# Two schedules in a fused block: side phases and copies of the convolution, order of work and copies of the rope stage

**Profiler page.** How to read it: one execution, slowest core, us unless ns; L and a number is a source line. 1 busy time by engine, 2 the same in 40 slices (tenths; PEclk the granted TensorE clock), 3 DMA queues, 4 the chain that set the end, 5 groups by cost and what they waited for, 6 DMA issues and landing times.

```text
span 1516.9 us, 27018 instructions
## 1 busy us (share of the span) xinstructions
PE 1366.9 (90%) x10138; PEld 1053.2 (69%) x10138; DVE 934.9 (62%) x2299; ACT 772.3 (51%) x2000; POOL 374.8 (25%) x402
## 2 busy tenths in 40 slices
PE   5998999899989997789999999999899999899974
PEld 4777778686868686567766766767667677667652
DVE  3346353635544564789677777776685786686633
ACT  3342433324241421477667476677576676676731
POOL 1113122203121320423222312332232232223000
PEclk8799999999999999799999999999999999999995
DMA  6510000000000000201101101111011011001000
GB/s 182 81 49 29 1 1 2 0 1 1 1 1 1 1 2 0 84 29 57 43 36 43 50 35 40 39 63 50 15 57 43 29 57 57 29 36 49 16 0 14
DMA packets 38480, 50.20 MB, mean 33 GB/s; under 512 B 7696, under 2 KB 19792, under 8 KB 37968
## 3 DMA queue, kind: packets, MB, share of 16 engines
q1 hardware_dynamic: 36736, 47.16, 9.5%
q10 hardware_dynamic: 1616, 1.32, 0.3%
HBM read 10.70 MB, written 4.19 MB: 10 GB/s over the span
## 4 chain that ended last, share of the span: by engine, by line
PE 33%; DVE 13%; ACT 9%; issue 3%; POOL 2%; DMA 0%; SPq 0%; DVEq 0%; POOLq 0%; PEldq 0%
PE bank L1643 7%; PE bank L1595 6%; PE bank L1625 6%; ACT r_prob L1709 4%; DVE r_ntop L1819 4%; PE bank L1669 4%; PE bank L1578 3%; PE bank L1574 2%; DVE r_by_cos L1810 2%; ACT r_probT L1725 1%; DVE r_kT L1801 1%; ACT r_straight L1700 1%; POOL r_crossed L1756 1%; DVE r_xn L224 1%; ACT r_ctxT L1720 1%
## 5 line engine op out<-in xcount | busy, mean ns | idle before, releaser
L1709 ACT ACTIVATE r_prob<-bank,r_ntop 128x512 f32<-128x512 f32 (+3 forms) x512 | 264.4, 526 | 260.7 <-DVE r_ntop L1819 259.2
L1819 DVE TENSOR_REDUCE r_ntop<-bank 128x1 f32<-128x512 f32 (+3 forms) x512 | 220.5, 482 | 55.6 <-PE bank L1603 54.7
L1756 POOL TENSOR_TENSOR r_crossed<-r_crossed,rope_sb 128x512 f32<-128x512 f32 x128 | 174.6, 1367 | 215.3 <-DMA r_crossed<-r_straight 215.0
L1595 PE MATMUL bank<-r_kT,r_qT 64*128 64x256 f32 (+1 forms) x1536 | 196.0, 374 | 29.5 <-ACT r_prob L1709 29.4
L1625 PE MATMUL bank<-ident,r_prob 128*128 128x128 f32 x1280 | 188.5, 283 | 9.2 <-DVE r_probT L1839 5.6
L1595 PEld LDWEIGHTS bank<-r_kT,r_qT 64*128 64x128 f32 x1536 | 128.3, 191 | 68.9 <-issue 62.3
L1625 PEld LDWEIGHTS bank<-ident,r_prob 128*128 128x128 f32 x1280 | 143.0, 142 | 41.8 <-issue 17.6
L1643 PE MATMUL bank<-r_probT,r_vals 128*64 128x512 f32 (+3 forms) x1024 | 151.7, 438 | 0.0
L1180 ACT ACTIVATE prob<-shifted 128x392 f32<-128x392 f32 x64 | 34.5, 539 | 209.8 <-DVE shifted L1325 209.8
L1340 DVE COPY z<-bank 128x512 f32<-128x512 f32 x128 | 81.4, 678 | 96.5 <-PE bank L1009 96.5
L1256 POOL TENSOR_TENSOR prob<-prob,inv 128x392 f32<-128x392 f32 x64 | 54.4, 850 | 348.8 <-DVE inv L1332 348.8
(11 more groups left out here) (245 smaller groups left out, 2366.0 us busy)
## 6 DMA issues: line engine op xcount, KB each, us to landing
r_crossed<-r_straight SPq DMA_DIRECT2D x256, 128.0 KB, 2.0
wqkv_sb<-in_L_attn_a_w_qkv_dram SPq DMA_DIRECT2D x1, 1536.0 KB, 7.8
wide<-in_L_attn_b_wqkv_dram SPq DMA_DIRECT2D x3, 512.0 KB, 3.5
out_dram<-x SPq DMA_DIRECT2D x6, 256.0 KB, 2.8
unmixed<-cmat SPq DMA_DIRECT2D x8, 128.0 KB, 3.1
wide<-unmixed SPq DMA_DIRECT2D x1, 1024.0 KB, 4.9
mixed<-wide SPq DMA_DIRECT2D x1, 1024.0 KB, 4.5
cmat<-mixed SPq DMA_DIRECT2D x8, 128.0 KB, 6.0
```

The lines of the kernel that those rows point to most:

```text
L1595: nc.tensor.matmul(dst[e][:, at + lo:at + hi], qT[rows[e], p, t * P:(t + 1) * P], kT[rows[e], p, lo:hi], start=(at + lo == 0), stop=False, ...
L1709: ins = nc.scalar.activation(prob[:, p % 2, e, OFF[t]:OFF[t] + w], SB[sring.slot((p, n, e))][:, at:at + w], ACT.Exp, bias=ntop[:, p % 2, e ...
L1756: nc.gpsimd.tensor_tensor(crossed[:, g % C, :], crossed[:, g % C, :], rope_sb[:, 1, :], ALU.mult)\
L1819: ins = nc.vector.tensor_reduce(ntop[:, p % 2, e, t:t + 1], SB[sring.slot((p, n, e))][:, at:at + w], AX_X, ALU.max, negate=True)
```

**Timings so far.**

| | before |
|---|---|
| time, median of 3 runs | 1517.89 us |
| profiled execution: its time, its span | 1518.67 us, 1516.9 us |
| TensorE (PE) busy | 1366.9 us, 90% |
| VectorE (DVE) busy | 934.9 us, 62% |
| ScalarE (ACT) busy | 772.3 us, 51% |
| GpSimd (POOL) busy | 374.8 us, 25% |
| mean granted TensorE clock | 0.956 of full speed |

**Computes.**

```python
x = x + attn_a(layernorm(x))   # each row of 16 tokens sees the rows up to two back; heads mixed by w_th
x = x + ffn(layernorm(x))      # tokens routed by top 8 of 64 slots, GRU cell, slot attention
x = x + attn_b(layernorm(x))   # rotary embedding, causal softmax over 512 tokens
x = x + ffn(layernorm(x))

# attn_a, the core ("convolution" in the kernel)
sim  = einsum('bhnid,bhnjd->bhnij', qw, kw)             # 16 queries, 5*16 + 1 keys, masked
attn = einsum('gh,bhnij->bgnij', w_th, softmax(sim))
out  = einsum('bhnij,bhnjd->bhnid', attn, vw) ... @ w_out + b_out

# attn_b, the core ("rope" in the kernel)
logits = einsum('bqhd,bkhd->bhqk', rope(q) / 8, rope(k)) + causal
ctx    = einsum('bhqk,bkhd->bqhd', softmax(logits), v)
out    = ctx @ wo
```

**Patch.** In the convolution, the phases of the side work are placed at other steps (the first four now all in the batch ahead); the sixteen products u of the next batch fall as 2, 6 and 8 on steps 8, 9 and 10 instead of 5, 5 and 6; TensorE makes y behind the transposes instead of ahead of them; and of the two copies of z in a step, ScalarE makes the one for `bl` = 1. In the rope stage all copies of transposed probabilities run on ScalarE (one in five was VectorE's), and a step has its first side phase and the transposes of the inverse sums ("r") ahead of the first transposes of probabilities ("t0"), and its second side phase ahead of the second projection ("q1").

```diff
-            U_BESIDE = {GROUPS: range(0, 5), GROUPS + 1: range(5, 10), GROUPS + 2: range(10, H)}
+            U_BESIDE = {GROUPS + 0: range(0, 2), GROUPS + 1: range(2, 8), GROUPS + 2: range(8, 16)}
...
-            SIDE = {(0, 8): 0, (0, 9): 1, (0, 10): 2, (1, 0): 3, (1, 1.5): 4, (1, 1): 5, (1, 2): 6, (1, 3): 7, (1, 4): 8,
-                    (1, 5): 9, (1, 6): 10, (1, 7): 11, (1, 8): 12, (1, 9): 13, (1, 10): 14, (1, 11): 15,
-                    **{(2, s + (0.5 if m else 0)): 16 + 2 * s + 1 - m for s in range(TILES) for m in range(2)}}
+            SIDE = {(0, 8.5): 0, (0, 8): 1, (0, 11.5): 2, (0, 11): 3, (1, 0.5): 4, (1, 0): 5, (1, 1.5): 6, (1, 1): 7,
+                    (1, 2): 8, (1, 3.5): 9, (1, 5.5): 10, (1, 8.5): 11, (1, 8): 12, (1, 9.5): 13, (1, 10.5): 14, (1, 11): 15,
+                    (2, 0.5): 16, (2, 0): 17, (2, 1.5): 18, (2, 1): 19, (2, 2.5): 20, (2, 2): 21, (2, 3.5): 22, (2, 3): 23}
...
+            def tokens(g, bl):
+
+                return z[:, :, 1 + GROUP * g * QROW:1 + GROUP * (g + 1) * QROW]\
+                    .rearrange("p h (r b q) -> p r b h q", r=2, b=2)[:, :, bl, :, :]
+
+            def z_bank(key):
+
+                return bank[ZB[zring.slot(key)]][:, :].rearrange("p (r h q) -> p r h q", r=2, q=QROW)
...
-                        if before is not None:
-                            pe_y(pe, before, s)
                         conv_side(pe, ffn_pe, prep_pe, it, s + 0.5)
...
                             pe_probT(pe, it, s - PT_LAG)
+                        if before is not None:
+                            pe_y(pe, before, s)
                         if 0 <= s - Z_LAG < GROUPS:
...
+                    def keep_z(it, g):
+                        key = ("z", g, 1)
+                        zring.wait_full(act, key, it)
+                        zring.free(nc.scalar.activation(tokens(g, 1), z_bank(key), ACT.Copy), key)
...
                                 keep_probT(it, s - PT_LAG)
+                            if 0 <= s - Z_LAG < GROUPS:
+                                keep_z(it, s - Z_LAG)
...
-                        for bl in range(2):
-                            key = ("z", g, bl)
-                            zring.wait_full(dve, key, it)
-                            zring.free(nc.vector.tensor_copy(
-                                tokens[:, :, bl, :, :],
-                                bank[ZB[zring.slot(key)]][:, :].rearrange("p (r h q) -> p r h q", r=2, q=QROW)), key)
+                        key = ("z", g, 0)
+                        zring.wait_full(dve, key, it)
+                        zring.free(nc.vector.tensor_copy(tokens(g, 0), z_bank(key)), key)
...
-            T_ON_ACT = [True, True, True, False, True]
+            T_ON_ACT = [True, True, True, True, True]
...
-            STEP = ["x", "s0", "t0", "q0", "r", "f0", "s1", "t1", "t2", "q1", "f1", "v", "s2", "q2", "t3", "t4"]
+            STEP = ["x", "s0", "f0", "r", "t0", "q0", "s1", "t1", "t2", "f1", "q1", "v", "s2", "q2", "t3", "t4"]
```

More of the change, by code:

```diff
@@ L1334, in keep_z @@
                     def keep_z(it, g):
-                        tokens = z[:, :, 1 + GROUP * g * QROW:1 + GROUP * (g + 1) * QROW]\
-                            .rearrange("p h (r b q) -> p r b h q", r=2, b=2)
-                        for bl in range(2):
-                            key = ("z", g, bl)
-                            zring.wait_full(dve, key, it)
-                            zring.free(nc.vector.tensor_copy(
-                                tokens[:, :, bl, :, :],
-                                bank[ZB[zring.slot(key)]][:, :].rearrange("p (r h q) -> p r h q", r=2, q=QROW)), key)
+                        key = ("z", g, 0)
+                        zring.wait_full(dve, key, it)
+                        zring.free(nc.vector.tensor_copy(tokens(g, 0), z_bank(key)), key)
                     def residual(it, n):
```

**Effect.** The edit saved 3.3% of the run time.

| | before | after |
|---|---|---|
| time, median | 1517.89 us (1517.56 to 1518.11, 4 runs) | 1466.15 us (1464.01 to 1474.51, 4 runs) |
| ratio | | 0.967, 95% interval 0.963 to 0.971 |
| profiled execution: time, span | 1518.67 us, 1516.9 us | 1464.01 us, 1462.2 us |
| mean granted TensorE clock | 0.956 | 0.966 |

In 25 further runs, beside the experiments, the kernel before took 1510.6 to 1526.2 us, at mean clocks of 0.964 to 0.951: single runs of this program differ by several us with the clock that they are granted.

The account below looks back on a forecast made before the run. The prediction took TensorE to bound both stages, with only its idle time to win: 1517.9 us less 10 for the convolution and 3 for the rope stage gives 1505 us, between 1486 and 1523, with 0.70 for faster by over 0.2%.

Parts of the forecast that it names:

- 10 us for the convolution: Convolution: the forecast's sum for this stage, 10 us less, mainly from TensorE's shorter wait for the copies of z.
- Most of the wait of 17.6 us for the copies of z goes: Convolution: ScalarE takes the second z copy, so most of TensorE's 17.6 us wait goes, but not all reaches the end.
- Other placement of side phases and of u is worth a few us either way: Convolution: earlier side phases and u's products spread as 2, 6 and 8 could be worth a few us either way.
- TensorE bounds both stages, its work stays the same, and only idle time can be won: Both stages: no TensorE work is removed; winnable idle time is some 45 us in the convolution, 47 in the rope stage.
- 3 us for the rope stage, from relief of VectorE: Rope stage: one copy per step leaves VectorE, shortening the wait for row maxima; sum 3 us less.
- The way to the other side: Rope stage: score banks held 0.2 us longer in 64 steps add 13 us, convolution gives 5; 1526 us; chance of slower 0.21.

**Why the prediction was wrong.**

The main cause of the outcome: in the kernel before TensorE was idle for 49.1 us of the convolution, 17.6 of them for the copies of z, 12.9 for the copies of the transposed probabilities and 5.2 between side phases. The new lists (`SIDE`, where the side phases stand, and `U_BESIDE`, where the products u do), the second copy of z on ScalarE and the new place of y (behind the transposes) brought the idle time to 22.6 us, and fewer stretches ran at a fallen clock. The convolution's part alone took the kernel from 1517.9 to 1481.3 us; of 35.3 us in its traces, 26.5 were idle time and 8.8 the same work done faster.

- **10 us for the convolution.** This is the step that failed: it measured 35.3 us in traces whose starts were equally slow. Only the wait for z had a price in the sum; a second wait of 12.9 us, for the copies of the transposes, had none, and neither had the new place of y. Of the 26.5 us of idle time that went, 10.8 were the wait for z, 8.4 the second wait and 5.2 waits between side phases.
- **Most of the wait of 17.6 us for the copies of z goes.** Right: with this copy moved alone it fell to 5.9 us and TensorE's idle time by 10.5; the kernel took 1509.0 us, 9 less. ScalarE's longer queue was also seen, in TensorE's waits for two other copies of ScalarE: 13.9 us instead of 12.9, and 4.1 instead of 3.2.
- **Other placement of side phases and of u is worth a few us either way.** Wrong in size. The lists alone gave 10 us (1507.7 us) and took the transposes' wait for their copied bank from 12.9 to 4.9 us. Two gaps of 3.14 us in it came from phase 8, GpSimd's subtraction of 1.9 us and ScalarE's exponential after it, at a step in which ScalarE's copy was needed at once. At step 2, beside the 3.8 us of y, ScalarE's wait cost TensorE nothing. How much is due to the spread of u was not separated; the waits for u's copies hardly moved (3.2 to 2.9 us).
- **The place of y had no term.** It took 7.0 us of idle time on top of lists and copy, mostly two waits between side phases that follow each other, and about 7 us of time in executions at a like clock.
- **TensorE bounds both stages, its work stays the same, and only idle time can be won.** The first two held: 10138 products before and after. The last did not. TensorE's busy time fell too, by 22.1 us over the profiled span. About 9.6 of them were the luck of the profiled execution: the same convolution program was busy for 489.3 us in one run and 498.9 in another, with 123 against 78 products from 60 to 75 us, at clocks of 1.00 and 0.56. The Trainium skill, page "TensorE: Matmul & The Clock Gate", section "What's actually happening", says that the number of slow products at a kernel's start changes from run to run; these two executions differ in the same way, 60 us into the span. Another 8.8 us went with the change. The clock falls stand beside gaps: after one of 3.14 us the eight products of z took 2.08 us instead of 1.13. But with the lists alone, behind six gaps of 0.91 us, they took 1.13 or 1.14 us three times, 1.64 once and 2.08 twice, so what a gap costs through the clock stays open.
- **The parts of the convolution add up.** Lists and copy give 10 and 9 us apart and 34.5 us together in the medians (1484.8 us), 28.3 in traces with equally slow starts. In idle time they nearly add up (6.2 and 10.5 us apart, 19.5 together); the rest is busy time, at a clock that fell in one of 31 stretches instead of four (lists alone) and nine (copy alone). Why the clock fell less is not shown.
- **3 us for the rope stage, from relief of VectorE.** Right in direction, mis-sized: alone it gave 10.8 us (1507.1 us), 8.8 in the trace. ScalarE's wait for the row maxima fell by 32 us and TensorE's wait for the scores' banks by 4. TensorE's direct wait of 5.6 us for VectorE's copies of the transposes, which had no term, went as well, and 6.4 us for another copy of ScalarE came instead. Copies and order were changed together in that run, so which of them gave the gain is open.
- **The way to the other side, ScalarE's queue holding the score banks 0.2 us longer in each step,** did not come: that wait of TensorE fell from 29.4 to 25.6 us, although ScalarE was busy for 31.5 us more in the stage (568.1 to 599.6).

The parts measured alone, 36.6 and 10.8 us, make 47.4 of the 51.7. The 4.3 that are left lie within the spread of single runs (1464.0 to 1474.5 us after).

**What to carry to other kernels.**

Where TensorE is busy for about 90%, as here, list all its waits, not only the one that the change names, and look for slower products behind each gap. Fixes of different gaps can be worth more together than apart, as here 28 to 35 us against 19, and testing them one at a time undersells them. Put a phase whose chain crosses slow engines beside the longest stretch of independent TensorE work, and do not let the copies that TensorE needs next stand behind it on an engine that works in order. Before a difference of about 10 us is explained, compare the granted clock of the same stretch in two executions of one program.

**What the runs showed of the hardware.**

- Two executions of the same instructions were granted clocks of 0.56 and 1.00 over the same 15 us, after both had 0.81 from 20 to 47 us; the one at 0.56 was busy for all of the 15 us. The convolution ended 9.8 us apart (568.5 and 558.7 us), and its idle time differed by 0.1 us only.
- A fall of the clock does not follow from the length of a gap alone: in one execution, behind six gaps of 0.91 us, the same eight products took 1.13 or 1.14 us three times, 1.64 once and 2.08 twice. Behind one of 3.14 us they took 2.08.
- The kernel before, unchanged, spread over 15.6 us in 25 runs (1510.6 to 1526.2) and over 0.6 us in the four beside the kernel after; its longest run had the lowest mean clock and its shortest the highest (1526.15 us at 0.951, 1510.58 us at 0.964).
